# Second stage of a two-stage graph network: edges multiplied once by the adjacency, sides and diagonal picked by selects on GpSimd

**Profiler page.** The page is one execution under the profiler, slowest core; times in us unless marked ns, Lnnn a source line. Parts: engine busy times, 40 slices in busy tenths (PEclk is TensorE's granted clock), DMA queues, the critical chain, the costliest instruction groups (busy, mean ns, idle before and its releaser), DMA issues. The chain is left out here.

```text
span 362.1 us, 5203 instructions; the slowest of 8 cores (354.8 to 362.1 us)
## 1 busy us (share of the span) xinstructions
PE 335.5 (93%) x1880; PEld 310.5 (86%) x1880; DVE 270.8 (75%) x570; ACT 168.9 (47%) x327; POOL 207.4 (57%) x216
## 2 busy tenths in 40 slices
PE   5959999999999999999999899889999999996980
PEld 4747988989989989989989889889989999995970
DVE  4636575675664788764868875939999889999987
ACT  1515345545536535528462767356606706606220
POOL 4021373250580494654577352647948998977984
PEclk9896999999999999999999999989999999999695
DMA  7980062010080000056200371031082010430213
GB/s 169 275 242 27 1 188 104 3 58 0 6 243 10 1 0 2 0 166 212 67 1 0 81 226 59 0 116 31 13 261 105 1 31 0 142 122 0 89 65 110
DMA packets 26538, 29.19 MB, mean 81 GB/s; under 512 B 1296, under 2 KB 26256, under 8 KB 26512
## 3 DMA queue, kind: packets, MB, share of 16 engines
q1 hardware_dynamic: 26368, 28.65, 25.7%
q10 hardware_dynamic: 144, 0.20, 0.1%
HBM read 23.34 MB, written 5.51 MB: 80 GB/s over the span
## 5 line engine op out<-in xcount | busy, mean ns | idle before, releaser
L879 POOL TENSOR_TENSOR val_lo<-val,val_hi 128x384 fp32r<-128x384 f32 x31 | 31.3, 1015 | 49.2 <-ACT val_hi L446 48.9
L617 DVE TENSOR_TENSOR pt_lo<-pp,pt_hi 128x512 fp32r<-128x512 f32 x48 | 32.5, 684 | 30.0 <-ACT pt_hi L439 30.0
L439 ACT CAST pt_hi<-pp 128x512 fp32r<-128x512 f32 x48 | 28.1, 586 | 51.4 <-PE pp L338 51.4
L1190 PE MATMUL l_pq<-kept_w_hi,ht_split 128*128 128x384 f32 x144 | 50.2, 348 | 0.1
L1191 PE MATMUL l_pq<-kept_w_lo,ht_split 128*128 128x384 f32 x144 | 49.4, 343 | 0.0
L1192 PE MATMUL l_pq<-kept_w_hi,ht_split 128*128 128x384 f32 x144 | 49.4, 343 | 0.0
L1657 POOL TENSOR_TENSOR l_val_lo<-l_val,l_val_hi 128x384 fp32r<-128x384 f32 x32 | 33.1, 1058 | 5.1 <-ACT l_val_hi L1267 5.1
L446 ACT CAST val_hi<-val 128x384 fp32r<-128x384 f32 x32 | 16.1, 514 | 32.5 <-DVE val L630 32.2
L1190 PEld LDWEIGHTS l_pq<-kept_w_hi,ht_split 128*128 128x128 f32 x144 | 28.1, 195 | 0.6 <-DVE l_val L1360 0.6
L1191 PEld LDWEIGHTS l_pq<-kept_w_lo,ht_split 128*128 128x128 f32 x144 | 28.0, 195 | 0.0
L1192 PEld LDWEIGHTS l_pq<-kept_w_hi,ht_split 128*128 128x128 f32 x144 | 27.8, 193 | 0.0
(11 more groups left out here) (232 smaller groups left out, 1057.6 us busy)
## 6 DMA issues: line engine op xcount, KB each, us to landing
xres<-in_x SPq DMA_DIRECT2D x4, 768.0 KB, 5.1
xin<-x_scratch SPq DMA_DIRECT2D x4, 768.0 KB, 5.3
xin<-in_x SPq DMA_DIRECT2D x3, 768.0 KB, 8.8
x_scratch<-xres SPq DMA_DIRECT2D x3, 768.0 KB, 3.7
adj_tr<-in_adj_t SPq DMA_DIRECT2D x8, 256.0 KB, 4.7
adj_n<-in_adj SPq DMA_DIRECT2D x8, 256.0 KB, 4.7
l_xres<-x_scratch SPq DMA_DIRECT2D x2, 768.0 KB, 6.3
out<-l_xres SPq DMA_DIRECT2D x2, 768.0 KB, 3.5
```

What stands on the lines that cost most here:

```text
L439: act.copy(pt_hi[:, m, w, :], bank[:]).then_inc(pt_hi_ready[s], 1)
L617: dve.tensor_tensor(pt_lo[:, m, w, :], bank[:], pt_hi[:, m, w, :].bitcast(F32), ALU.subtract).then_inc(empty, 1)
L879: pool.tensor_tensor(val_lo[:, i, 0:H], val[:, i, :], val_hi[:, i, 0:H].bitcast(F32), ALU.subtract).then_inc(val_lo_ready[s], 1)
L1190: pe.matmul(out_ap, l_hi, r_hi, start=(n == 0), stop=False)
```

**Timings so far.**

- time, median of 3 runs: 361.63 us (360.38 to 364.05)
- profiled execution, slowest core (its time and its span): 362.1 us
- spans of the 8 cores in it: 354.8 to 362.1 us
- granted TensorE clock, core 3, 270 to 320 us / 320 to 340 us: 1.00 / 0.84
- TensorE busy, share of the span: 93%
- VectorE / GpSimd / ScalarE busy: 75% / 57% / 47%

**Task.**

```python
h = jnp.maximum(_layernorm(x, axis=-1), 0.0)
u = jnp.einsum('bld,bmd->blm', h, h) / jnp.sqrt(d)
p = softmax(u, axis=-1)
delta = p * adjacency
attn = delta / (jnp.sum(delta, axis=2, keepdims=True) + 1e-10)
h_left  = h @ W_left.T  + b_left
h_self  = h @ W_self.T  + b_self
h_right = h @ W_right.T + b_right
attn_left  = jnp.where(j > i, attn, 0.0)
attn_right = jnp.where(j < i, attn, 0.0)
diag_a = jnp.diagonal(attn, axis1=1, axis2=2)
ctx = attn_left @ h_left + diag_a[..., None] * h_self + attn_right @ h_right
o = layernorm(ctx, eps=1e-12) * gamma + beta
x = x + relu(relu(o))
```

**Change tried.** Before, GpSimd selected the two triangles of the adjacency ahead of time (`m_lr`), VectorE multiplied the exponentials by each triangle and picked the diagonal by a multiply with the identity and an accumulation per graph, and the high and low parts were made of both sides at once. Now VectorE multiplies the exponentials once by the adjacency (`ea`), the high and low parts are made of that one tile, and GpSimd selects the two sides out of the high part and out of the low part, and the diagonal out of `ea`; ScalarE sums the diagonal's rows. In the last group all of this is done in two halves of two graphs, the scores are summed before the first value is read out, and GpSimd's list has a new order.

```diff
-            def masked(t, table):
-                dve.wait_ge(e_ready, t + 1)
-                dve.wait_ge(masks_ready, t + 1)
-                dve.tensor_tensor(et[:, LEFT], e[:], m_lr[:, LEFT], ALU.mult)
-                dve.tensor_tensor(et[:, RIGHT], e[:], m_lr[:, RIGHT], ALU.mult).then_inc(et_masked, 1)
-            def diagonal(t, graphs=range(G)):
-                for i in graphs:
-                    last = dve.scalar_tensor_tensor(e_diag[:, i, :], e[:, i, :], adj_diag[:, G * t + i:G * t + i + 1],
-                                                    ident[:], ALU.mult, ALU.mult, accum_out=diag[:, i:i + 1])
-            def context_low(t):
-                dve.wait_ge(et_hi_ready, t + 1)
-                dve.tensor_tensor(et_lo[:], et[:], et_hi[:].bitcast(F32), ALU.subtract).then_inc(et_lo_ready, 1)
+            def masked(t, part=0):
+                cut = parts_of(t)[part]
+                dve.wait_ge(e_ready, part_done(t, part))
+                dve.wait_ge(adj_loaded, 16 * (t + 1))
+                dve.tensor_tensor(ea[:, cut], e[:, cut], adj_tr[:, cut], ALU.mult).then_inc(ea_ready, 1)
+            def edges_low(t, part=0):
+                cut = parts_of(t)[part]
+                dve.wait_ge(ea_hi_ready, part_done(t, part))
+                dve.tensor_tensor(ea_lo[:, cut], ea[:, cut], ea_hi[:, cut].bitcast(F32), ALU.subtract).then_inc(ea_lo_ready, 1)
...
+            def edges_high(t, part):
+                cut = parts_of(t)[part]
+                act.wait_ge(ea_ready, part_done(t, part))
+                act.copy(ea_hi[:, cut], ea[:, cut]).then_inc(ea_hi_ready, 1)
+            def diagonal(t, part):
+                cut = parts_of(t)[part]
+                act.wait_ge(diag_picked, part_done(t, part))
+                for i in range(cut.start, cut.stop):
+                    summed = act.activation(e_diag[:, i, :], e_diag[:, i, :], ACT.Copy, accum_out=diag[:, i:i + 1])
+                summed.then_inc(diag_ready, 1)
...
+            def pick(dst, src, n, compare, sign):
+                return pool.affine_select(out=dst, in_=src, compare_op=compare, fill=0.0, base=0,
+                                          pattern=[[0, n], [-sign, S]], channel_multiplier=sign)
+            def pick_diagonal(t, part=0):
+                cut = parts_of(t)[part]
+                pool.wait_ge(ea_ready, part_done(t, part))
+                pick(e_diag[:, cut], ea[:, cut], cut.stop - cut.start, ALU.is_equal, 1).then_inc(diag_picked, 1)
+            def pick_sides(t, part=0):
+                cut = parts_of(t)[part]
+                n = cut.stop - cut.start
+                pool.wait_ge(ea_hi_ready, part_done(t, part))
+                pick(et_hi[:, LEFT, cut], ea_hi[:, cut].bitcast(F32), n, ALU.is_gt, 1)
+                pick(et_hi[:, RIGHT, cut], ea_hi[:, cut].bitcast(F32), n, ALU.is_gt, -1)
+                pool.wait_ge(ea_lo_ready, part_done(t, part))
+                pick(et_lo[:, LEFT, cut], ea_lo[:, cut].bitcast(F32), n, ALU.is_gt, 1)
+                pick(et_lo[:, RIGHT, cut], ea_lo[:, cut].bitcast(F32), n, ALU.is_gt, -1).then_inc(et_ready, 1)
...
             def iteration(t):
                 for i in range(G):
                     value_low(LEFT, i, t)
+                pick_diagonal(t)
                 front_inverse(t)
-                for i in range(G):
+                value_low(RIGHT, 0, t)
+                pick_sides(t)
+                for i in range(1, G):
                     value_low(RIGHT, i, t)
-                pool.wait_ge(et_masked, t + 1)
-                masks(t + 1)
...
             def last_iteration(t):
                 end_inverse(t - 1)
-                lows(0, t)
+                value_low(LEFT, 0, t)
+                pick_diagonal(t, 0)
+                pick_sides(t, 0)
+                value_low(RIGHT, 0, t)
                 before_affine(0)
+                lows(1, t)
+                pick_diagonal(t, 1)
+                pick_sides(t, 1)
                 before_affine(1)
-                lows(1, t)
                 before_affine(2)
                 last_inverse(0)
                 lows(2, t)
...
                 moments(END, t - 1, c[(t - 1) % 2])
+                sum_scores(t, table)
                 value_out(LEFT, 0, table)
-                sum_scores(t, table)
+                masked(t, 0)
                 value_out(RIGHT, 0, table)
-                masked(t, table)
-                diagonal(t)
+                edges_low(t, 0)
+                masked(t, 1)
                 value_out(SELF, 0, table)
-                context_low(t)
-                dve.wait_ge(diag_ready, t + 1)
+                edges_low(t, 1)
```

More of the change, by code:

```diff
@@ L995, in l1_phase @@
         adj_tr = sb("adj_tr", [P, G, S])
-        m_lr = sb("m_lr", [P, 2, G, S])
         val = [sb(f"val{w}", [P, G, H]) for w in (LEFT, RIGHT)]
@@ L1007, in l1_phase @@
         diag = sb("diag", [P, G])
-        et = sb("et", [P, 2, G, S])
+        ea = sb("ea", [P, G, S])
+        ea_hi = sb("ea_hi", [P, G, S], F32R)
+        ea_lo = sb("ea_lo", [P, G, S], F32R)
         et_hi = sb("et_hi", [P, 2, G, S], F32R)
@@ L1030, in l1_phase @@
         last_stored, final_stored = kept["last_stored"], kept["final_stored"]
-        masks_ready = sem("masks_ready")
         cross_copied, cross_turned = sem("cross_copied"), sem("cross_turned")
         u_step, e_ready = sem("u_step"), sem("e_ready")
-        diag_ready, et_masked = sem("diag_ready"), sem("et_masked")
-        et_hi_ready, et_lo_ready = sem("et_hi_ready"), sem("et_lo_ready")
+        ea_ready, ea_hi_ready, ea_lo_ready = sem("ea_ready"), sem("ea_hi_ready"), sem("ea_lo_ready")
+        et_ready = sem("et_ready")
+        diag_picked, diag_ready = sem("diag_picked"), sem("diag_ready")
         val_hi_ready, val_lo_ready = sem("val_hi_ready"), sem("val_lo_ready")
@@ L1086, in wait_front, with parts_of, part_done, part_of @@
                 engine.wait_ge(p_empty[n], use)
+        def parts_of(t):
+            return (slice(0, G),) if t < groups - 1 else (slice(0, G // 2), slice(G // 2, G))
+        def part_done(t, part):
+            return t + part + 1
+        def part_of(t, i):
+            return 0 if t < groups - 1 else i // (G // 2)
         def jobs(t):
@@ L1134, in iteration @@
                 if t < groups - 1:
-                    sp.wait_ge(masks_ready, t + 1)
+                    sp.wait_ge(ea_ready, t + 1)
                     sp.dma_start(adj_tr[:], adj_t_g[t + 1]).then_inc(adj_loaded, 16)
@@ L1224, in context @@
             def context(t, i, table):
-                pe.wait_ge(et_lo_ready, t + 1)
+                pe.wait_ge(et_ready, part_done(t, part_of(t, i)))
                 pe.wait_ge(val_lo_ready, val_step(t, RIGHT, i))
@@ L1297, in iteration @@
                     ex = act.activation(e[:, i, :], e[:, i, :], ACT.Exp, scale=SCALE, accum_out=z_sum[:, t % 2, i:i + 1])
-                ex.then_inc(e_ready, 1)
+                    if i + 1 in [cut.stop for cut in parts_of(t)]:
+                        ex.then_inc(e_ready, 1)
                 if t == 0:
@@ L1306, in iteration @@
                 for n_done, (w, i) in enumerate(highs):
[L1307 to L1311, removed]
+                    if t < groups - 1 and n_done == 2:
+                        edges_high(t, 0)
+                    if t < groups - 1 and n_done == G:
+                        diagonal(t, 0)
+                    if t == groups - 1 and n_done in (1, 2):
+                        edges_high(t, n_done - 1)
+                    if t == groups - 1 and n_done in (2, 4):
+                        diagonal(t, n_done // 2 - 1)
+                    if t >= 1 and n_done == (G if t < groups - 1 else 3):
                         if t >= 3:
@@ L1394, in sum_scores @@
                     dve.tensor_tensor(e[:, two, :], e[:, two, :], u[:, :, 1, :], ALU.add).then_inc(empty, 1)
-            def masked(t, table):
-                dve.wait_ge(e_ready, t + 1)
-                dve.wait_ge(masks_ready, t + 1)
-                dve.tensor_tensor(et[:, LEFT], e[:], m_lr[:, LEFT], ALU.mult)
-                dve.tensor_tensor(et[:, RIGHT], e[:], m_lr[:, RIGHT], ALU.mult).then_inc(et_masked, 1)
-            def diagonal(t, graphs=range(G)):
-                for i in graphs:
-                    last = dve.scalar_tensor_tensor(e_diag[:, i, :], e[:, i, :], adj_diag[:, G * t + i:G * t + i + 1],
-                                                    ident[:], ALU.mult, ALU.mult, accum_out=diag[:, i:i + 1])
-                if i == G - 1:
-                    last.then_inc(diag_ready, 1)
-            def context_low(t):
-                dve.wait_ge(et_hi_ready, t + 1)
-                dve.tensor_tensor(et_lo[:], et[:], et_hi[:].bitcast(F32), ALU.subtract).then_inc(et_lo_ready, 1)
+            def masked(t, part=0):
[7 more added lines that the diff above has]
+                dve.tensor_tensor(ea_lo[:, cut], ea[:, cut], ea_hi[:, cut].bitcast(F32), ALU.subtract).then_inc(ea_lo_ready, 1)
             def residual(t):
@@ L1430, in iteration @@
```

(10 more changed lines are left out.)

**Predicted.** TensorE was taken to pace groups 1 and 2, leaving gains only in the last group: -2 us earlier start, +2 GpSimd, -1 contention, about -1 us in all. It predicted 360.6 us, range 357 to 364.

**Outcome.** The kernel now needs 0.73% more time.

The changed kernel takes 364.88 us (median of 6 runs, 364.24 to 365.16) against 362.19 us of the kernel before (6 runs): a ratio of 1.0073, 95% interval 1.0043 to 1.0102, so about 2.6 us slower.

A forecast was written before the change was run, and what follows sets the result against it.

The forecast's parts named there:

- The middle groups stay as they are, within 1 us: Groups 1 and 2, second stage: GpSimd gains about 2 us of work, fitting its idle time; length unchanged within 1 us.
- What VectorE saves moves no end: Groups 1 and 2, second stage: TensorE, busy all 30.00 us, sets the pace, so VectorE's savings gain nothing.
- The first context of the last group is about 2 us earlier: Last group: TensorE recovers perhaps 2 us of its 3.6 us wait for the edges' low parts.
- the 3.6 that were forecast: Last group: VectorE's stretch from first mask to low parts shrinks from 5.9 to about 2.3 us, some 3.6 us earlier.
- GpSimd's ten half selects cost 3.5 us, by half the time of a whole one: Last group, GpSimd's list: ten half selects at about 0.35 us each, half of 657 ns, add 3.5 us.
- GpSimd's third normalisation ends about 2 us later, and VectorE's residuals wait with it: Last group: the normalisation ending at 343.05 ends about 2 us later; the VectorE residual reading it waits too.
- Less contention shortens GpSimd by 1 us: Last group: less contention from VectorE may shorten GpSimd's instructions by about 1 us.
- The earlier start: Last group: the earlier first context, counted as -2 us in the sum.
- The strongest way to the other side: GpSimd's 2 us per middle group delay contexts in two groups, its selects the tail by 2 us: about 366 us.

**Why the prediction was wrong.**

The main cause of the 2.6 us is a wait on ScalarE. In groups 1 and 2 the change put ScalarE's sums of the diagonal ahead of the centring of the previous group and of the next group's input, and behind GpSimd's select of the diagonal, which itself stood behind four low parts of values on GpSimd. ScalarE stood 2.1 us for the select in group 2, and as long in group 1; TensorE's transposes of the next group's input stood for ScalarE, and group 2 went from 26.3 to 29.3 us, group 1 from 26.2 to 26.8 us. With that one select moved ahead of the four low parts, and nothing else, both groups went back to 26.2 us and the kernel took 361.6 us, a ratio of 0.9961 (0.9930 to 0.9993) to the kernel before; with the sums moved behind the rounding of the transposed rows instead, also 361.6 us, ratio 0.9976 (0.9942 to 1.0009). The changed kernel had 1.0073. With that order mended the change is a small gain.

- **The middle groups stay as they are, within 1 us.** This is the step that failed: they lost 3.6 us together. The prediction weighed GpSimd's added work, some 2 us a group, against its idle time, and found room. The work did fit: with all five selects in place and only one of them moved, the groups took 26.2 us, with GpSimd busy 22.8 us of the first and 25.4 us of the second. What had no room was the order. ScalarE was busy only 13 of 26 us in these groups, and it was not looked at; but it goes through one list, and a sum that stands for a late select holds the centrings behind it, which the transposes need. In group 2 the inverse that the first centring uses was ready at 302.4 us and ScalarE free at 304.9 us, and it began at 308.2 us.
- **What VectorE saves moves no end.** That was said of groups 1 and 2, and it held there: with the wait gone they took what they took before. Group 0 was not costed, and it is the change's one gain: 29.2 us before, 26.7 us after in the median of the cores. There VectorE set the pace: in the kernel before all cores took 29.2 us, whether TensorE's granted clock over the first 4 us was 0.57 or 1.00, and the next group's scores stood for VectorE. Its two masks took 3.5 and 1.5 us there, beside a GpSimd addition of 3.2 us, and the diagonal came on top; the single multiply of the changed kernel took 2.4 us. No run takes these two apart, so how much of the gain each gave is not shown. On the slowest core of either profile, where the clock was 0.57, the gain is 1.5 us.
- **The first context of the last group is about 2 us earlier.** It was 1.6 us earlier, 13.4 instead of 15.0 us after the scores. In part that was luck: VectorE's stretch from the first multiply to the end of the low parts was to take 2.3 us and took 3.6, but it began 0.9 us earlier after the scores, so it ended 3.3 us earlier, near the 3.6 that were forecast.
- **GpSimd's ten half selects cost 3.5 us, by half the time of a whole one.** They took 4.7 us: 0.4 to 0.6 us each, not 0.35. A select of 256 columns took 0.47 us in the mean, well over half of the 0.64 us of most selects of 512.
- **GpSimd's third normalisation ends about 2 us later, and VectorE's residuals wait with it.** It ended 25.2 us after the scores instead of 23.6, 1.6 us later, and VectorE stood 3.4 us for the three normalisations, which it had not done before. With the five selects of the last group's second half cut to 4 columns, which leaves that part of the computation out, these waits were 2.0 us and the last group 42.0 instead of 43.0 us. With the second normalisation put ahead of the second half's selects instead, it stayed at 43.0 us: the length of that list decides, not its order at that place.
- **Less contention shortens GpSimd by 1 us.** The size came out: the three normalisations took 7.6 us instead of 8.6. That it was contention is argued, as the order of both lists changed with it. Yet the last group lost 0.6 us where the sum had it gain 1. The earlier start was counted as a gain of its own, beside GpSimd's delay; but where VectorE stands for GpSimd the start no longer reaches the end, and what counts there is GpSimd's list.
- **The strongest way to the other side** was named as contexts delayed by GpSimd's work in the middle groups, at 366 us. The side and nearly the time were met, by another mechanism.

So the sum that the profiles give is: group 0 by -2.5 us, group 1 by +0.6, group 2 by +3.0, the last group by +0.6. That is +1.7 us in the medians of the cores, and +2.5 us on the slowest core of either profile, where group 0 gained only 1.5 us and the last group lost 0.4. Measured were 2.6 us; the prediction had 0 for the first three groups and -1 for the last.

**What to carry to other kernels.**

When work moves between engines, draw the list of every engine that the new data passes through, the half idle ones too, and ask at each new wait what stands behind it: here a wait of 2 us on an engine that was busy half the time cost 3.6 us, and moving one 0.64 us instruction up its list gave it back. A small result that another engine needs in the middle of its list belongs at the head of the producer's list, or its consumer belongs at the end of its own. An earlier start is a gain only if the engine that ends the stretch is the one that starts earlier.

**What the runs showed of the hardware.**

A delay on ScalarE came back as a delay on VectorE one group later, through an instruction of four columns. In the changed kernel VectorE's `l_q` instruction ended at 294.59 us, with the end of GpSimd's normalisation at 294.56 us, after 2.51 us; with ScalarE's sums moved behind the rounding of the transposed rows the normalisation ended at 292.25 us, and `l_q` at 292.27 us after 0.74 us. The Trainium skill, page "SBUF — State Buffer", section "SBUF: two separate sides", says that a VectorE instruction with two SBUF inputs and a GpSimd instruction that reads SBUF exclude each other for the whole instruction, and the later one blocks. The trace agrees: the VectorE instruction, which reads two tiles, ends within 0.03 us of the GpSimd one in both kernels.

TensorE's clock did not follow from the idle time alone. With VectorE's low part of the edges put back behind the right values, TensorE stood 2.06 to 2.08 us in one piece ahead of the transposes of group 2 on all eight cores. Over the 7.5 us from then on the granted clock was 0.77 on seven of them, a mean over its two levels of 1.2 and 2.4 GHz, and 1.00 on the eighth; what parted that core from the others stays open. Group 2 took 30.3 to 30.4 us on the seven and 28.8 us on the one, the last group 41.4 to 41.5 us and 43.1 us: the two together came to the same, so the total hides the longer contexts. In the changed kernel TensorE stood 0.94 and then 1.0 to 1.1 us, 7.6 us apart, and the clock stayed at 1.00 on all eight.
